# Stage 5's kept expert weights spread by DMA, and stage 1's scores in 64 by 64 tiles with half of the mask on TensorE

**Profiler page.** One profiled execution on the slowest core, in us unless ns is written; L12 is line 12 of the kernel. 1 busy time (PEld: TensorE's weight loads), 2 busy tenths in 40 slices (PEclk: granted clock), 3 DMA queues, 4 the chain that ended last, 5 costly groups with the idle time before them and its releaser, 6 DMA issues.

```text
span 794.1 us, 18851 instructions
## 1 busy us (share of the span) xinstructions
PE 718.8 (91%) x7725; PEld 372.5 (47%) x7725; DVE 492.0 (62%) x1136; ACT 398.2 (50%) x732; POOL 109.0 (14%) x103
## 2 busy tenths in 40 slices
PE   6899999986999878999968869999998899999996
PEld 3454545453555543444426445555655334443332
DVE  0673544445889867667557876666664666728552
ACT  2737474735676753434442324656554435553454
POOL 1380313120000000000023544112110000000000
PEclk9999999998999999999977999999999999999998
DMA  8400000000000013552200000000000000000000
GB/s 352 168 4 1 3 0 3 1 4 1 2 2 0 1 30 80 108 109 61 47 0 1 1 0 1 2 4 4 3 4 3 0 1 0 0 1 0 14 14 26
DMA packets 6863, 21.00 MB, mean 26 GB/s; under 512 B 576, under 2 KB 576, under 8 KB 6272
## 3 DMA queue, kind: packets, MB, share of 16 engines
q1 hardware_dynamic: 6784, 19.88, 8.7%
HBM read 18.70 MB, written 1.18 MB: 25 GB/s over the span
## 4 chain that ended last, share of the span: by engine, by line
PE 66%; DVE 16%; ACT 7%; issue 7%; DMA 2%; POOL 1%; DVEq 0%; SPq 0%; ACTq 0%
PE bank L1771 5%; PE bank L2370 4%; PE bank L2296 4%; PE bank L2009 4%; PE bank L1802 3%; PE bank L2349 3%; PE bank L2306 3%; PE bank L1997 3%; PE bank L2002 3%; PE bank L2131 2%; PE bank L1815 2%; DVE sb_rowmax L1135 2%; PE bank L2192 2%; PE bank L2196 2%; PE bank L2285 2%
## 5 line engine op out<-in xcount | busy, mean ns | idle before, releaser
L1771 PE MATMUL bank<-sb_xT,sb_arena 128*128 128x512 f32 x128 | 58.9, 608 | 6.5 <-DMA sb_arena<-w 6.5
L887 ACT ACTIVATE sb_arena<-bank 128x512 f32<-128x512 f32 x64 | 34.8, 607 | 48.5 <-PE bank L2162 48.5
L1451 DVE TENSOR_REDUCE sb_rowmax<-bank 128x4 f32<-128x512 f32 x64 | 41.2, 685 | 23.6 <-PE bank L2153 23.6
L616 ACT ACTIVATE sb_arena<-bank 128x512 f32<-128x512 f32 x64 | 36.1, 601 | 28.3 <-PE bank L1771 28.1
L1065 DVE TENSOR_TENSOR sb_arena<-bank,sb_arena 128x512 f32<-128x512 f32 x32 | 20.9, 686 | 46.0 <-PE bank L1815 46.0
L791 ACT ACTIVATE sb_arena<-bank 128x512 f32<-128x512 f32 x36 | 21.5, 597 | 47.4 <-PE bank L1997 47.4
L531 POOL TENSOR_TENSOR sb_arena<-sb_la,sb_consts 128x1024 f32<-128x1024 f32 x16 | 31.6, 1982 | 88.7 <-PE bank L1802 69.3
L1771 PEld LDWEIGHTS bank<-sb_xT,sb_arena 128*128 128x128 f32 x128 | 24.7, 195 | 37.4 <-issue 35.7
L1684 DVE TENSOR_TENSOR sb_arena<-sb_arena,bank 128x512 f32<-128x512 f32 x32 | 21.0, 683 | 29.7 <-PE bank L2353 22.0
L2009 PE MATMUL bank<-sb_arena,sb_w 128*128 128x512 f32 x72 | 36.0, 600 | 3.0 <-DVE sb_arena L1352 3.0
L742 ACT ACTIVATE sb_arena<-sb_arena 128x512 f32<-128x512 f32 x32 | 20.1, 629 | 35.6 <-DVE sb_arena L1140 35.5
(11 more groups left out here) (338 smaller groups left out, 1602.5 us busy)
## 6 DMA issues: line engine op xcount, KB each, us to landing
sb_arena<-weights_by_expert SPq DMA_DIRECT2D x16, 512.0 KB, 8.0
sb_w<-w SPq DMA_DIRECT2D x1, 2646.5 KB, 22.4
sb_w<-w SPq DMA_DIRECT2D x1, 1736.0 KB, 16.3
sb_consts<-consts SPq DMA_DIRECT2D x1, 1404.0 KB, 10.6
sb_arena<-w SPq DMA_DIRECT2D x2, 512.0 KB, 5.5
sb_ctxT<-ctx SPq DMA_DIRECT2D x1, 1024.0 KB, 12.5
out<-sb_xT SPq DMA_DIRECT2D x4, 256.0 KB, 2.5
sb_xT<-x SPq DMA_DIRECT2D x1, 768.0 KB, 7.9
```

The lines of the kernel that those rows point to most:

```text
L616: act.activation(BC[:, n, :], bank[(4, 5, 0, 1)[n % 4]][:], ACT.Copy).then_inc(s_vev, 1)
L887: act.activation(probT4[k % 2][:, g].rearrange("p b j q -> p (b j q)"), by_key[g][:], ACT.Exp).then_inc(s_e4, 1)
L1451: dve.tensor_reduce(rowmax4[k % 2][:, 4 * g:4 * g + 4], bank[n][:].rearrange("p (j t) -> p j t", j=4), AX, ALU.max).then_inc(s_mx4, 1)
L1771: pe.matmul(bank[(4, 5, 0, 1)[n % 4]][:], bc_w_tiles[:, n, :], cols(c), start=True, stop=True).then_inc(s_v, 1)
```

**Old kernel.**

- time, median of 3 runs: 803.98 us (803.6 to 805.56)
- time of the profiled execution: 795.91 us
- its span: 794.1 us
- granted TensorE clock, mean: 0.975
- busy: TensorE, VectorE, ScalarE, GpSimd: 718.8, 492.0, 398.2, 109.0 us
- stage 1, mask addition (VectorE, line 1129): 32 of 0.683 us
- stage 1, row maximum (VectorE, line 1135): 32 of 0.683 us
- stage 1, subtraction (VectorE, line 1140): 32 of 0.692 us
- stage 1, copy of queries (VectorE, line 1109): 0.802 us each, four in a chunk
- stage 5, weighting of hidden values (VectorE, line 1684): 32 of 0.683 us

**Task.**

```python
# stage 1
qh = _split_heads(q @ Wq.T + bq)
kh = _split_heads(k @ Wk.T + bk)
vh = _split_heads(v @ Wv.T + bv)
scores = jnp.einsum('bhsd,bhtd->bhst', qh, kh) / jnp.sqrt(jnp.asarray(DEPTH, jnp.float32))
scores = scores + mask * -1000000000.0
attn = jax.nn.softmax(scores, axis=-1)
out = jnp.einsum('bhst,bhtd->bhsd', attn, vh)

# stage 5, kept_w: routing weights of the pairs that fit each expert's capacity
xe = xf[kept_tok]
h = jax.nn.gelu(jnp.einsum('ecd,ehd->ech', xe, fc1_w) + fc1_b[:, None, :], approximate=False)
oe = jnp.einsum('ech,edh->ecd', h, fc2_w) + fc2_b[:, None, :]
contrib = oe * kept_w[..., None]
y = jnp.zeros((N, Cx), x.dtype).at[kept_tok.reshape(-1)].add(contrib.reshape(-1, Cx))
sh = jax.nn.gelu(xf @ sh1_w.T + sh1_b, approximate=False) @ sh2_w.T + sh2_b
```

**Change tried.** Stage 5: the kept weights stay float32, are turned once, stored to DRAM and read back by 32 DMA transfers, each of which spreads one expert's 512 weights over 128 partitions into one of six slots; the products that spread them are gone, and the bias product is one float32 product for each chunk. Stage 1: queries are held in two copies instead of four; the scores of two steps are issued together, as tiles of 64 rows by 64 columns; the mask of odd steps is added by a product of the identity with the mask, accumulated in the bank, and the mask of even steps by VectorE as before. In odd steps VectorE reads the scores from PSUM. The loop over stage 1's middle chunks is unrolled.

```diff
-            if front in (fronts[0], fronts[2]):
+            if front in fronts[0:3]:
...
-    qg = take(4 * CHUNK).rearrange("p (g n) -> p g n", g=4)
+    qg = take(4 * CHUNK)[:, 0:2 * CHUNK].rearrange("p (g n) -> p g n", g=2)
...
+    LATE, EARLY = 0, 1
+    spread_uses = []
+    for c in range(AHEAD, NCH):
+        for i in range(16):
+            if i % 2 == 0:
+                spread_uses.append((LATE, c, i // 2))
+            for early in range(AHEAD):
+                if (c, i) in ADD_AT[early]:
+                    spread_uses.append((EARLY, early, ADD_AT[early].index((c, i))))
+    SLOTS = 6
+    spread5 = [w_sb[2][:, bass.ts(i, CHUNK)] for i in range(SLOTS)]
+
+
+    s_slot5 = [s_x0, s_x_in, s_ctx, s_const, s_b_in, s_c_in]
+    s_cd5, s_wt5 = s_w[1], s_w[2]
+
+    def spread_at(kind, c, e):
+
+        u = spread_uses.index((kind, c, e))
+        return spread5[u % SLOTS], s_slot5[u % SLOTS], 16 + 16 * (u // SLOTS + 1)
...
+        sync.wait_ge(s_ct5, 1)
+        sync.dma_start(by_expert5.rearrange("e (k t) -> (e k) t", t=P), kept_T5).then_inc(s_cd5, 16)
+        sync.wait_ge(s_cd5, 32)
+        for u, (kind, c, e) in enumerate(spread_uses):
+            if u >= SLOTS:
+                before, c0, e0 = spread_uses[u - SLOTS]
+                if before == LATE:
+                    wait(sync, s_h5, 16 * (c0 - AHEAD) + 2 * e0 + 2)
+                else:
+                    wait(sync, s_cm, E5 * c0 + e0 + 1)
+            sync.dma_start(spread5[u % SLOTS], by_expert5[e:e + 1, bass.ts(c, CHUNK)].to_broadcast([P, CHUNK]))\
+                .then_inc(s_slot5[u % SLOTS], 16)
+            if u == 3:
+                sync.dma_start(weights_T5[0:E5, :], by_expert5).then_inc(s_wt5, 16)
...
-            for n in range(2):
-                act.activation(combT5[0:24, 1024 * n:1024 * n + 1024], bank[4 + n][0:24, :].bitcast(BF16), ACT.Copy)\
-                   .then_inc(s_ct5, 1)
+            act.activation(kept_T5, bank[4][:, 0:P], ACT.Copy).then_inc(s_ct5, 1)
...
-                for g in (0, 1) if piece == 1 else (2, 3):
-                    dve.tensor_scalar(qg[:, g, :], bank[4][:], const("group")[:, g:g + 1], qb[:, g:g + 1], ALU.mult,
-                                      ALU.add).then_inc(s_qg, 1)
+                g = piece - 1
+                dve.tensor_scalar(qg[:, g, :], bank[4][:], const("group")[:, g:g + 1], qb[:, g:g + 1], ALU.mult,
+                                  ALU.add).then_inc(s_qg, 1)
...
+            def masked_scores(u):
+
+                s = bank[2 + u % 3][:] if u % 2 else prob[u % 3]
+                return s.rearrange("p (h t) -> p h t", h=8)
+
             def maxima(u):
-                wait(dve, s_ms, 8 * c + u + 1)
-                dve.tensor_reduce(rowmax[u % 3][:], prob[u % 3].rearrange("p (h t) -> p h t", h=8), AX, ALU.max).then_inc(s_mx, 1)
+                if u % 2:
+                    wait(dve, s_s, 8 * c + u + 1)
+                else:
+                    wait(dve, s_ms, 4 * c + u // 2 + 1)
+                dve.tensor_reduce(rowmax[u % 3][:], masked_scores(u), AX, ALU.max).then_inc(s_mx, 1)
 
             def less_max(u):
                 wait(dve, s_mx, 8 * c + u + 1)
-                s = prob[u % 3].rearrange("p (h t) -> p h t", h=8)
-                dve.tensor_tensor(s, s, rowmax[u % 3][:].unsqueeze(2).to_broadcast([P, 8, SEQ]), ALU.subtract).then_inc(s_sb, 1)
+                if u % 2:
+                    wait(dve, s_tp, 8 * c + u - 2)
+                dve.tensor_tensor(prob[u % 3].rearrange("p (h t) -> p h t", h=8), masked_scores(u),
+                                  rowmax[u % 3][:].unsqueeze(2).to_broadcast([P, 8, SEQ]), ALU.subtract).then_inc(s_sb, 1)
...
-                if i < 8:
+                if i < 8 and i % 2 == 0:
...
-            step(dve.tensor_tensor(kw5, kw5, wt5, ALU.mult))
-
-            step(dve.tensor_copy(cpart5[:, :, 0, :], kw5))
-            step(dve.tensor_tensor(kw5, kw5, cpart5[:, :, 0, :], ALU.subtract))
-            step(dve.tensor_copy(cpart5[:, :, 1, :], kw5))
-            step(dve.tensor_tensor(kw5, kw5, cpart5[:, :, 1, :], ALU.subtract))
-            dve.tensor_copy(cpart5[:, :, 2, :], kw5).then_inc(s_rk, 1)
+            dve.tensor_tensor(kept_by_e.rearrange("p (e k) -> p k e", e=E5), kw5, wt5, ALU.mult).then_inc(s_rk, 1)
...
-            wait(dve, s_cb6, (E5 + 1) * c + e + 1)
+            spread, landed, count = spread_at(EARLY, c, e)
+            wait(dve, landed, count)
             wait(dve, s_ca, k - 1)
-            dve.tensor_tensor(weighted5[k % 2], out5[k], bank[6][:], ALU.mult).then_inc(s_cm, 1)
+            dve.tensor_tensor(weighted5[k % 2], out5[k], spread, ALU.mult).then_inc(s_cm, 1)
...
-                wait(dve, s_cb5, 8 * n + i // 2 + 1)
+                spread, landed, count = spread_at(LATE, c, i // 2)
+                wait(dve, landed, count)
                 if i >= 4:
                     wait(dve, s_f2, 17 * n + i - 3)
                 else:
                     wait(dve, s_f2, 17 * n)
-                dve.tensor_tensor(hid5[i % 4], act5[i % 4], bank[4][:], ALU.mult).then_inc(s_h5, 1)
+                dve.tensor_tensor(hid5[i % 4], act5[i % 4], spread, ALU.mult).then_inc(s_h5, 1)
...
-            def scores(u):
-                wait(pe, s_ms, 8 * c + u - 2)
-                if u == 0:
+            def scores(k):
+
+                wait(pe, s_sb, 8 * c + 2 * k - 2)
+                wait(pe, s_ms, 4 * c + k)
+                if k == 0:
                     wait(pe, s_kx, 4 * c + 4)
-                if u < 2:
-                    wait(pe, s_qg, 4 * c + 2 + 2 * u)
-                k = u // 2
+                    wait(pe, s_qg, 2 * c + 2)
                 for gg in range(2):
-                    for b in range(2):
-                        q = (2 * k + b) * SEQ
-                        mm = pe.matmul(bank[2 + u % 3][64 * b:64 * b + 64, 256 * gg:256 * gg + 256],
-                                       qg[:, 2 * (u % 2) + gg, q:q + SEQ], kx[:, 2 * k + b].rearrange("p j t -> p (j t)"),
-                                       start=True, stop=True)
-                mm.then_inc(s_s, 1)
+                    for half in range(2):
+                        r = slice(64 * half, 64 * half + 64)
+                        for b in range(2):
+                            q = (2 * k + b) * SEQ
+                            mm = pe.matmul(bank[2 + (2 * k + half) % 3][64 * b:64 * b + 64, 256 * gg:256 * gg + 256],
+                                           qg[r, gg, q:q + SEQ], kx[r, 2 * k + b].rearrange("p j t -> p (j t)"),
+                                           start=(gg == 0), stop=True, skip_group_check=(gg == 1))
+                        if gg == 1 and half == 0:
+                            mm.then_inc(s_s, 1)
+                pe.matmul(bank[2 + (2 * k + 1) % 3][:].rearrange("p (h t) -> p h t", h=8), ident,
+                          mneg[:].unsqueeze(1).to_broadcast([P, 8, SEQ]), start=False, stop=True,
+                          skip_group_check=True).then_inc(s_s, 1)
...
-                    scores(i)
+                if i < 8 and i % 2 == 0:
+                    scores(i // 2)
...
-                for k in range(16):
-                    mm = pe.transpose(bank[4 + k // 8][0:24, :].bitcast(BF16)[:, (k % 8) * P:(k % 8 + 1) * P],
-                                      cpart5[:, k].rearrange("p i e -> p (i e)"), ident_bf)
-                mm.then_inc(s_tr5, 1)
+                pe.transpose(bank[4][:, 0:P], kept_by_e, ident).then_inc(s_tr5, 1)
...
-        def spread5(c, e):
-            wait(pe, s_h5, 16 * (c - AHEAD) + 2 * e)
-            pe.matmul(bank[4][:], sel8v[0:24, e, :], combT5[0:24, bass.ts(c, CHUNK)], start=True, stop=True).then_inc(s_cb5, 1)
-
-        def spread_ahead5(c, e):
-            if c == 0 and e == 0:
-                wait(pe, s_eo, AHEAD_EXPERTS)
-            elif e == 0:
-                wait(pe, s_resid, 5 * NCH + NORM_ORDER.index(c - 1) + 1)
-            wait(pe, s_cm, E5 * c + e)
-            pe.matmul(bank[6][:], sel8v[0:24, e, :], combT5[0:24, bass.ts(c, CHUNK)], start=True, stop=True).then_inc(s_cb6, 1)
-
         def bias5(acc, c, start):
-            for n in range(3):
-                mm = pe.matmul(acc, b2p[0:24, n, :], combT5[0:24, bass.ts(c, CHUNK)], start=(start and n == 0), stop=(n == 2))
-            return mm
+            pe.wait_ge(s_wt5, 32)
+            pe.wait_ge(s_fold, FOLD)
+            return pe.matmul(acc, w(5, "b2")[0:E5, :], weights_T5[0:E5, bass.ts(c, CHUNK)], start=start, stop=True)
...
-                j = i - lag + 1
-                if j >= 0 and j % 2 == 0 and j < 16:
-                    spread5(c, j // 2)
                 for early in range(AHEAD):
-                    if (c, i - 2) in ADD_AT[early]:
-                        spread_ahead5(early, ADD_AT[early].index((c, i - 2)))
                     if (c, i - 2) == SUM_AT[early]:
-                        wait(pe, s_cm, E5 * early + E5)
-                        bias5(bank[6][:], early, True).then_inc(s_cb6, 1)
```

(40 more changed lines are left out.)

**Effect.** The edit saved 2.5% of the run time.

The kernel after takes 783.8 us, median of 4 runs (780.4 to 786.4), against 803.8 us before (801.6 to 805.6): ratio 0.975, with a 95% interval of 0.9705 to 0.9795, or 16 to 24 us. The forecast was 792 us in a range of 784 to 799; the direction was right, the gain was 20.0 us instead of 12.

A forecast was written before the change was run, and what follows sets the result against it. The prediction took TensorE to bound stage 1, and stage 5's last two chunks until VectorE limits their first eight steps. From 804.0 us it took 5 for stage 1 and 7 for stage 5: 792 us, range 784 to 799.

The forecast's parts named there:

- the sum: Whole kernel: 804.0 us less 5 for stage 1 and 7 for stage 5, giving 792.
- TensorE is the limit there: Last two chunks of stage 5: TensorE never idles before the change.
- The price of the selecting products, 9 us for 32: Stage 5: dropping 32 spreading products, 12.3 us busy but overlapping their neighbours, saves nearer 9 us.
- The bias products cancel: Stage 5: 12 short bias products against 4 two-pass ones make no difference in time.
- VectorE becomes the limit in the first eight steps and takes back 2 to 3 us: Stage 5: three VectorE operations, 2.05 us a step, become the limit and take back about 2 to 3 us.
- The broadcasts land in time: Stage 5: 32 broadcasts of 256 KB in about 70 us should land in time.
- Stage 1 gives 5 to 6 us: Stage 1: part of TensorE's some 9 us of idle time is won, 5 to 6 us, unrolled loop included.
- The 64 by 64 tiles overlap: Stage 1: tiles on separate rows overlap and halve the scores' 33.8 us, saving 17; mask products cost 16.5.
- TensorE then stands alone as the limit: Stage 1: VectorE loses 17 us of work, leaving TensorE the only limit, with some 9 us idle to win.
- The rival: Stage 1: 64-row tiles don't overlap, masks cost 16.5 us against no saving, 809.5 us; slower given 0.06.
- The unrolled loop gives next to nothing: Stage 1: the unrolled loop was included in the 5 to 6 us, with no size of its own.

The follow-up runs named there:

- stage 5's part alone: Kernel before with only stage 5's change (weights spread by DMA, one float32 bias product, no selecting products), stage 1's loop not unrolled: 790.2 us against 804.0, ratio 0.984.
- stage 1's part alone: Kernel before with only stage 1's change, unrolled loop included, stage 5 as before: 794.1 us against 804.0, ratio 0.9907.

**Why the prediction missed.**

The measured time, 783.8 us, lies 0.2 us below the range of 784 to 799. The main cause of the measured gain is that TensorE's sequence in the last two chunks of stage 5 lost its 32 selecting products (those that spread an expert's weights over 128 partitions): the stretch of those experts fell from 75.0 to 63.2 us, and stage 5's part alone made the kernel 13.9 us faster (ratio 0.984, interval 0.9792 to 0.9887). Of the 8 us of gain that the forecast lacked, some 5 are there, where it had 7 us; the others came with stage 1's part, which alone made the kernel 9.9 us faster where the sum had 5.

**TensorE is the limit there: right.** It was busy 74.8 of 75.0 us before, and what left its sequence left the time, but for 2.4 us of new waits.

**The price of the selecting products, 9 us for 32: this step failed.** It was taken from their 12.3 us of busy time, cut because durations overlap, 0.28 us each. Counted from start to start in the timeline they took 14.9 us, 0.47 each. From the first up product to the start of the last down product, in us:

| | before | after |
|---|---|---|
| float32 products of 128 rows, 0.86 each | 57.1 | 57.1 |
| 32 selecting products, some 0.5 us of waits beside them included | 14.9 | none |
| bias products of three chunks | 2.9 | 3.7 |
| further waits of TensorE | under 0.1 | 2.4 |
| stretch | 75.0 | 63.2 |

A selecting product that stands alone, as 22 do, costs 0.52 us: 0.22 for its columns and 0.3 for going from tiles of 128 rows to one of 24 and back. In the four pairs a pair costs 0.73. With each of the 32 issued twice the stretch grew by only 0.20 us for each, and with all of them made 128 rows high, still bf16, it fell from 75.0 to 68.6 us. So at least 6.4 of the 11.8 us saved in this stretch were the price of the smaller row tile, and the kernel could have had those without any DMA: with that edit alone it ran at 794.5 us against 802.7. The Trainium skill, TensorEngine Tiling (Array Packing), under Key Properties, says that changing the tiling mode drains TensorE. By that rule the traces agree, with 0.3 us for a change and back and none between two neighbours of 24 rows. They also show the weight load of a product behind a change starting with it, and not 0.2 to 0.3 us ahead as at full height; whether the price is the drain or the load is not separated. The bias product of the kernel after pays for the change too: it is float32 with 8 rows, and from start to start it takes 1.05 us, where a product of 128 rows takes 0.86.

**The bias products cancel: nearly right.** They went from 2.9 to 3.7 us in the stretch, as the new one pays the same change of tile; the last one stands between the last down product and the end, a stretch that went from 9.5 to 10.2 us.

**VectorE becomes the limit in the first eight steps and takes back 2 to 3 us: the mechanism was right, the size too large there.** From the first up product to the first bias product, the stretch went from 21.0 to 16.0 us, so these steps gave 5.0 us where the forecast left about 1. VectorE is indeed back to back after, three operations in 1.93 us (720.20 to 722.13) against the 2 x 0.86 = 1.72 that TensorE needs:

```profile
720.20 0.68 DVE L1716 TENSOR_TENSOR sb_arena<-sb_arena,sb_w 128x512 f32<-128x512 f32 x1
720.80 0.68 DVE L1698 TENSOR_TENSOR sb_ctxT<-sb_arena,sb_w 128x512 f32<-128x512 f32 x1
721.52 0.69 DVE L1702 TENSOR_TENSOR sb_arena<-sb_arena,sb_ctxT 128x512 f32<-128x512 f32 x1
722.13 0.69 DVE L1716 TENSOR_TENSOR sb_arena<-sb_arena,sb_w 128x512 f32<-128x512 f32 x1
```

But TensorE starts with four up products that need nothing of VectorE, and lives off this lead. Its down products (line 2394) follow at 1.71 us until 719.06 us and at 1.93 only behind it, so that VectorE took back 0.5 us up to the bias product:

```profile
717.35 1.02 PE L2394 MATMUL bank<-sb_arena,sb_w 128*128 128x512 f32 x2
...
719.06 1.07 PE L2394 MATMUL bank<-sb_arena,sb_w 128*128 128x512 f32 x2
...
720.94 1.13 PE L2394 MATMUL bank<-sb_arena,sb_w 128*128 128x512 f32 x2
...
722.87 1.13 PE L2394 MATMUL bank<-sb_arena,sb_w 128*128 128x512 f32 x2
```

Most of the 2.4 us of waits, 1.6, came later, in a place that the forecast didn't name: ScalarE made a layer norm before the next hidden values, VectorE then waited 2.9 us for them, and TensorE for VectorE:

```profile
738.56 1.98 PE L2394 MATMUL bank<-sb_arena,sb_w 128*128 128x512 f32 x4 [1.15 <-DVE sb_arena L1716]
```

That the waits add up to the 2 to 3 us of the sum is luck.

**The broadcasts land in time: right.** In this kernel's waits of VectorE from 705 us to the end no line waits for a transfer:

```profile
DVE sb_arena L1716 <- ACT sb_arena L991: 25.6, 7, 12.2
DVE sb_xT L143 <- ACT sb_rstd L138: 4.2, 1, 4.2
DVE sb_resid L1758 <- PE bank L2390: 3.9, 2, 2.6
DVE sb_resid L1755 <- PE bank L2390: 1.0, 1, 1.0
```

**Stage 1 gives 5 to 6 us: near in its stretch, its reason only in part.** The 64 by 64 tiles overlap, so that the scores took 18.0 us instead of 33.8, and the masks on TensorE gave that back with 19.0 (forecast: 17 saved, 16.5 spent). VectorE's busy time fell from 93.7 to 77.4 us, and TensorE's wait for the exponentials of the probabilities that it turns from 12.3 to 4.6 us. The stretch from the first query projection to stage 2 fell from 115.8 to 110.4 us, and to 108.9 with stage 1's part alone; the old code took up to 118.1 us in other profiles, at a mean granted clock of 0.92 instead of 0.96. That TensorE then stands alone as the limit is not borne out: it is idle 12.1 of the 110.4 us (19.0 of 115.8 before), and with the same tiles and query copies but all masks back on VectorE, which takes 9.7 us of work from TensorE and gives VectorE 10.0, the kernel took 795.6 us against 794.1. So no gain is shown for moving half of the masks to TensorE; what the tiles, the fewer query copies and the loop give each was not measured one by one, but for the loop. The rival, tiles that don't overlap and 809.5 us, is refuted by the 18.0.

**The unrolled loop gives next to nothing: wrong in the time.** With it alone the kernel took 797.5 us against 804.0 (ratio 0.9939, 0.9908 to 0.9969). The trace doesn't place the gain in the stage whose loop it is, 116.8 us there against 115.8 to 118.1 in the five profiles with the loop. From the first query projection of stage 1 to the first query product of stage 4, these five took 304.1, 307.6, 307.7, 308.3 and 305.8 us, and the one with the loop alone unrolled 304.0, so the traces bear out 2.7 us on average and nothing against the best of the five. What varies among the five goes with the granted clock: stage 2's gate products, with the same instructions, took 101.2 us at a mean of 1.00 in one of them and 104.5 us at 0.97 in another. The clock is not all of it: of the timed executions, one with the loop unrolled at a mean clock of 0.975 took 796.9 us and four at 0.973 took 796.3 to 798.1, where two of the kernel before at 0.975 took 799.8 and 800.5. So some 3 us of the 6.5 remain at an equal clock. Where they arise, and whether the unrolling also keeps the clock up, stays open with one profile of that kernel; the kernel after with its loop kept was not measured.

**The baseline.** The sum was made from a trace with a span of 794.1 us and subtracted from a timed median of 804.0. A second profile of the same kernel has 803.1 us, with stage 0 5.6 us longer and stages 2 and 3 3.4 us longer. Between the first profile of before and that of after the difference is 11.9 us, near the 12 forecast, but that is no confirmation: the experts' stretch gave 11.8 us where 7 were forecast for all of stage 5, and the stretches that the change doesn't touch happened to be lighter in that profile of before than in the other, by 5.6 and 3.4 us. With each part alone the kernel gained 13.9 and 9.9 us against the timed median, 23.8 together, where the whole change has 16 to 24 us.

**What to carry to other kernels.**

A short product between full ones is not priced by its own duration, busy or cut for overlap: take the distance from start to start in the timeline, with and without it, and see whether its neighbours get longer. Count the places and not only the products: one between full ones costs 0.52 us here, the second of a pair 0.21. A product with few rows among products of 128 rows costs a change of row tile, about 0.3 us here; zero rows that make it full height can be cheaper, and take one memset. And before a sum is subtracted from a timed median, compare the profiled execution's own time with that median.

**What the runs showed of the hardware that was not expected.**

- bf16 and float32 products of 128 rows alternate without loss: 0.22 and 0.86 us from start to start.
- Going from 128 rows to 24 and back adds 0.3 us to a bf16 product, and going to 8 rows and back adds 0.4 to a float32 one: with it the sequence is 1.24 us longer (723.84 to 726.80 us, less 2 x 0.86), where one of 128 rows would make it 0.86 longer.
- Among products of 128 rows a weight load starts 0.2 to 0.3 us ahead of its product; where the height changes from 128 to 24 rows or back, it starts with it (743.04 and 743.36 us).
- Quarter tiles of 64 rows by 64 columns run four at a time in float32: at full clock four instructions of 256 columns start within 0.03 us and the next four 0.22 us after the first, where tiles of 128 rows by 64 columns start in twos, 0.22 us apart. 256 instructions took 18.0 us, against 33.8.
- 32 transfers, each spreading one row of 2 KB over 128 partitions, took a median of 3.5 us from issue to landing, and the 16 DMA engines moved 221 GB/s in the 20 us when they were wanted most. Busy time of the kernel after, from 708.8 us:

```profile
core 0: us, PE busy (x) PEld busy (x) DVE busy (x) ACT busy (x) POOL busy (x), PEclk, DMA share, GB/s
708.80:728.50 19.70, 19.70 (x45) 7.90 (x44) 17.66 (x28) 9.35 (x14) 0.00 (x0) 1.00 0.81 221
```
